# A transformer block with adaptive layer norm on 8 cores: TensorE turns the token rows and makes the modulation rows

## The chip, the cores and the metric

The kernel runs on the 8 cores of one Trainium2 chip. Every core runs the same program on its own data, and nothing is exchanged between cores. The metric is the device time in microseconds (us) of the slowest core. A core has the engines TensorE (PE in the profile, its weight loads PEld), VectorE (DVE), ScalarE (ACT), GpSimd (POOL) and SyncE (SP), which here only issues DMAs. Each engine runs its own instructions in order; semaphores tie them together.

## What is computed

One token sequence x of 2048 rows by 1024 goes through an attention part and a feed-forward part, each normalised and modulated by a conditioning vector c:

```python
mod = (silu(c) @ wmod).reshape(1, 6, 1, -1)      # c: 1 x 1024, wmod: 1024 x 6144
sa, ca, ga, sb, cb, gb = ...                     # six rows of 1024
ga, gb = sign(.) * max(abs(.), 0.25)
h = layernorm(x) * (1 + ca) + sa
x = x + ga * attention(h, Wq, Wk, Wv, Wo)        # 32 query heads of 32, 8 key heads, causal, rotary
h = layernorm(x) * (1 + cb) + sb
x = x + gb * ffn(h)                              # top-1 of 8 experts, rank 16
```

All of it is float32. The kernel keeps the precision by splitting each operand of the big products into a leading part of type float32r and the rest, and by adding three products (leading x leading, leading x rest, rest x leading).

## The kernel before

Each core makes the keys and values of all 2048 tokens and then the queries, attention and feed-forward of its own 256. `ca` must be known before the weights of keys and values can be scaled, `sa` before the bias rows can be made; the other four parts (`ga`, `gb`, `sb`, `cb`) are wanted only later.

**Modulation.** The matrix wmod lies in memory turned, so that one DMA of 512 KB brings 128 of its 6144 columns as partitions. VectorE multiplies each such tile with the vector silu(c), laid out on all partitions, and sums along the row (`modulate`, L759): 48 such instructions make 48 columns of `modulation`. Of these, 8 (`ca`) stand before everything, 8 (`sa`) come in the start, 3 behind them, then 6 per chunk, the rest among the queries, and 3 in steps 8, 9 and 10 of attention. The tiles go through a ring of three, loaded by SP (`load_mod`, L430).

**Chunks.** The tokens come in four chunks of 512. The chunk's rows arrive twice: by tokens (`x_rows`, L434, loaded by SP, for the layer norm statistics in `row_stats`, L788), and by columns (`x_t` into `raw_ring`, L1136, loaded by POOL), for the products. ScalarE copies a quarter of the turned chunk as leading part (`split_hi`, L585), GpSimd subtracts for the rest (`split_lo`, L1124). Both parts lie in `split_ring`, six quarters. On TensorE a chunk is: `values(n, j)` for the four tiles of tokens (24 products of 256 columns each), `keys(n+1)` (48 products of 512 columns, L1233), in the middle of it `turn_stats` (L1226, L1227: the statistics as rows), and `finish_keys`, which adds the bias rows. VectorE and GpSimd then rotate the keys (`rope_products` L850, `rotate` L1141), and SP stores them to memory (`store_split`, L449).

**Start.** TensorE spreads silu(c) (L1397), then makes keys(0), values(0,0) and values(0,1), the bias parts (L1204), turn_stats(0) and `finish_values(0, 0)` (L1257).

**Queries.** Four times `queries(u)`; their weights (`in_wq`) come through `raw_ring` as well (`load_raw`), and VectorE scales and splits them (L764). Between the products of the last two stand the first units of the scan for row maxima (`max_unit`, L1327 and L1330, taken by `take_max`, L872), which need `q_stack` and `k_stack` read back from memory. `order_queries(1)` waits for `q_stack` and stands on ScalarE ahead of `rope_hi(10)`.

**Attention.** Eight heads of 14 steps each. A step on TensorE is scores (L1347, L1351), maxima of later heads, values (L1370) and sums (L1385, L1390); ScalarE takes the exponential (L707), GpSimd adds (L1190). A list made by `steps_of_maxima` says which maxima units stand in which step; a unit uses bank 4 or 5 in turn and waits until VectorE has read the unit two before. The output weights are split along the way, and the projection (L1453) is done in the last head and behind it. Then comes the feed-forward part, in which `turn_rows` (L1488) turns 16 tiles of 128 by 128 by `nc.tensor.transpose`.

## Time and profile before

| what | value |
|---|---|
| median of 3 runs | 473.0 us (465.61 to 475.64) |
| the profiled execution | 465.13 us |
| its span, first to last instruction, slowest core | 463.3 us (the cores: 455.3 to 463.3) |
| PE, PEld, DVE, ACT, POOL busy | 374.9, 267.0, 310.1, 161.2, 202.6 us |
| DMA | 75.5 MB, mean 163 GB/s |

The rows below are from this one execution, on the core with the span of 463.3 us. What lies around the span is 465.13 - 463.3 = 1.8 us. A row of a timeline gives start, length, engine, line, operation, output<-inputs, count, and in square brackets the engine's idle time before it with what ended it. A busy share is no proof of a bound: the argument has to come from which wait ends last in each stage.

### The profile page before, as it was taken

Reading aid. Unit: us, or ns where it says so; the run is one execution under the profiler, and the core shown is the slowest. Engines: PE = TensorE matmul, PEld = TensorE weight load, DVE = VectorE, ACT = ScalarE, POOL = GpSimd, SP = SyncE. Lnnn points to the kernel's source line nnn. Section 1 sums busy time; section 2 is a strip of 40 time slices with the busy share of each in tenths; the row PEclk is TensorE's granted clock in tenths of the full one; section 3 lists DMA queues with packets and bytes.
Section 4 is the critical chain, followed back from the end, with each engine's and each line's share of the span. In section 5 each row is a group of like instructions: output and inputs, shape, how many; then the busy total and the mean of one; then the engine's idle time right before and its main releaser. Section 6 shows DMA issues by size and latency. Waiting matters only on the chain.

```text
span 463.3 us, 8371 instructions; the slowest of 8 cores (455.3 to 463.3 us)
## 1 busy us (share of the span) xinstructions
PE 374.9 (81%) x3369; PEld 267.0 (58%) x3369; DVE 310.1 (67%) x545; ACT 161.2 (35%) x273; POOL 202.6 (44%) x141
## 2 busy tenths in 40 slices
PE   3029444799939996999687987999999999989976
PEld 3028402678817962878364755565666656657864
DVE  2676643999759976967656678767676767610385
ACT  2141302052133052061411253555555555453221
POOL 1415600175327250252110086759586866886200
PEclk9999855699967998799987798999999999999998
DMA  7999996688878847679694214631505051010202
GB/s 172 294 298 301 260 278 186 220 290 251 220 262 243 269 153 265 180 226 286 175 266 106 92 46 97 195 87 64 150 2 149 12 139 48 4 48 0 93 0 91
DMA packets 29798, 75.50 MB, mean 163 GB/s; under 512 B 3632, under 2 KB 13120, under 8 KB 28864
## 3 DMA queue, kind: packets, MB, share of 16 engines
q1 hardware_dynamic: 27024, 65.02, 45.9%
q0 software_dynamic: 2736, 9.96, 8.9%
q8 instruction: 26, 0.43, 0.4%
q14 instruction: 12, 0.10, 0.1%
HBM read 67.59 MB, written 7.35 MB: 162 GB/s over the span
## 4 chain that ended last, share of the span: by engine, by line
PE 38%; DVE 10%; DMA 10%; POOL 4%; issue 3%; ACT 1%; SPq 1%; DVEq 0%; POOLq 0%; ACTq 0%
PE psum_banks L1327 10%; PE psum_banks L1370 7%; PE psum_banks L1347 7%; PE psum_banks L1453 5%; DMA raw_ring<-in_wq 4%; DVE products L759 3%; DMA q_stack<-q_split 2%; POOL prob_sums L1190 2%; DVE part_max L872 2%; PE psum_banks L1385 2%; DMA x_rows<-in_x_rows 2%; PE psum_banks L1330 2%; PE psum_banks L1233 1%; PE psum_banks L1351 1%; DMA wmod_ring<-in_wmod_t 1%
## 5 line engine op out<-in xcount | busy, mean ns | idle before, releaser
L872 DVE TENSOR_REDUCE part_max<-psum_banks 128x1 f32<-128x512 f32 x128 | 86.3, 686 | 35.8 <-PE psum_banks L1327 22.1
L707 ACT ACTIVATE probs<-psum_banks 128x1024 f32<-128x1024 f32 (+6 forms) x112 | 74.7, 686 | 93.8 <-PE psum_banks L1351 87.4
L759 DVE CUSTOM_DVE_ANT_0 products<-wmod_ring,c_rows 128x1024 f32<-128x1024 f32 x48 | 78.0, 1624 | 31.4 <-DMA wmod_ring<-in_wmod_t 27.1
L1327 PE MATMUL psum_banks<-k_stack,q_by_sub 96*128 96x512 f32 (+1 forms) x160 | 72.9, 473 | 14.3 <-DVE part_max L872 9.4
L1190 POOL TENSOR_TENSOR prob_sums<-prob_sums,probs 128x896 f32<-128x896 f32 (+4 forms) x40 | 76.1, 1903 | 6.0 <-POOL prob_sums L1190 0.4
L1233 PE MATMUL psum_banks<-split_ring,w_kv 128*128 128x512 f32 x192 | 49.7, 419 | 23.2 <-DVE w_kv L764 23.2
L1141 POOL TENSOR_TENSOR rotated<-c_wide 128x256 f32<-128x256 f32 x12 | 13.6, 1134 | 123.7 <-DVE c_wide L851 96.2
L1124 POOL TENSOR_TENSOR split_ring<-raw_ring,split_ring 128x1024 fp32r<-128x1024 f32 x16 | 40.4, 2526 | 49.7 <-ACT split_ring L585 49.6
L1347 PE MATMUL psum_banks<-q_stack,k_stack 97*128 97x512 f32 (+4 forms) x192 | 57.2, 365 | 2.0 <-ACT probs L707 2.0
L1233 PEld LDWEIGHTS psum_banks<-split_ring,w_kv 128*128 128x128 f32 x192 | 38.5, 204 | 33.0 <-issue 24.3
L1233 PE MATMUL psum_banks<-w_kv,split_ring 128*128 128x256 f32 x384 | 53.1, 298 | 0.0
L1233 PEld LDWEIGHTS psum_banks<-w_kv,split_ring 128*128 128x128 f32 x384 | 50.3, 204 | 3.7 <-issue 2.4
L1327 PEld LDWEIGHTS psum_banks<-k_stack,q_by_sub 96*128 96x128 f32 x160 | 32.1, 203 | 28.5 <-DVE part_max L872 20.0
L1370 PE MATMUL psum_banks<-probs,v_all 128*32 128x256 f32 (+15 forms) x1024 | 41.7, 286 | 0.0
L1347 PEld LDWEIGHTS psum_banks<-q_stack,k_stack 97*128 97x128 f32 x192 | 35.0, 194 | 9.7 <-issue 4.1
L888 DVE RECIPROCAL o_rec<-psum_banks 128x64 f32<-128x64 f32 x32 | 15.8, 526 | 26.3 <-PE psum_banks L1390 26.3
L621 ACT ACTIVATE rotated_hi<-rotated 128x512 fp32r<-128x512 f32 x12 | 7.6, 631 | 70.5 <-POOL rotated L1142 70.5
L1233 PE MATMUL psum_banks<-x_own,split_ring 128*128 128x256 f32 x192 | 30.3, 312 | 0.0
L1370 PEld LDWEIGHTS psum_banks<-probs,v_all 128*32 128x32 f32 x1024 | 23.1, 109 | 11.2 <-ACT probs L707 4.3
L1233 PEld LDWEIGHTS psum_banks<-x_own,split_ring 128*128 128x128 f32 x192 | 27.4, 213 | 3.4 <-issue 2.8
L1351 PE MATMUL psum_banks<-masks_bf 128*128 128x32 bf16 (+1 forms) x192 | 26.7, 191 | 0.0
L585 ACT ACTIVATE split_ring<-raw_ring 128x1024 fp32r<-128x1024 f32 x16 | 16.6, 1057 | 24.8 <-DMA raw_ring<-in_x_t 24.8
(144 smaller groups left out, 517.2 us busy)
## 6 DMA issues: line engine op xcount, KB each, us to landing
wmod_ring<-in_wmod_t SPq DMA_DIRECT2D x48, 512.0 KB, 7.2
raw_ring<-in_x_t POOLq DMA_DIRECT2D x16, 512.0 KB, 8.0
x_rows<-in_x_rows SPq DMA_DIRECT2D x16, 512.0 KB, 10.4
k_stack<-k_split SPq DMA_DIRECT2D x8, 512.0 KB, 5.3
wo_raw<-in_wo SPq DMA_DIRECT2D x8, 512.0 KB, 6.0
raw_ring<-in_wq SPq DMA_DIRECT2D x5, 512.0 KB, 7.4
v_all<-in_wkv SPq DMA_DIRECT2D x4, 512.0 KB, 10.6
trig<-in_trig SPq DMA_DIRECT2D x8, 256.0 KB, 8.5
```

Source lines behind the costliest of these rows:

```text
L585: nc.scalar.activation(split[:, q % SPLIT_RING, 0], raw[:, q % RAW_RING], ACT.Copy).then_inc(hi_done, 1)
L707: nc.scalar.activation(dst, src, ACT.Exp, scale=SCORE_SCALE).then_inc(prob_ready, 1)
L759: nc.vector.tensor_tensor_reduce(junk[:], wm[:, i % MOD_RING], c_bc[:], 1.0, 0.0, ALU.mult, ALU.add, accum_out=mod[:, m:m + 1]).then_inc(w ...
L872: ins = nc.vector.tensor_reduce(part_max[:, s, key:key + 1], bank, op=ALU.max, axis=AX.X)
L1124: nc.gpsimd.tensor_tensor(split[:, q % SPLIT_RING, 1], raw[:, q % RAW_RING], split[:, q % SPLIT_RING, 0].bitcast(F32), ALU.subtract).then_ ...
L1190: nc.gpsimd.tensor_tensor(acc[:, :, kb * OWNB:], first, tile(kb), ALU.add).then_inc(sum_added, 1)
L1233: last = nc.tensor.matmul(dst, lhs(l, kt), rhs(r, kt), start=first and i == 0, stop=False)
L1327: last = nc.tensor.matmul(bank[:, col:col + n], q_sub[g % 2][:, s], ks[v][0:STACK, key:key + n], start=True, stop=not diagonal)
L1347: nc.tensor.matmul(dst, ks[v][:, kb * P:(kb + 1) * P], qs[v][:, j:j + per_bank, OWN - w:], start=True, stop=False)
L1351: last = nc.tensor.matmul(dst, ident_b, mask, start=False, stop=True)
L1370: last = nc.tensor.matmul(psum[j * HD:(j + 1) * HD, bank, OWN - w:OWN], v_all[:, kb, g * HD:(g + 1) * HD], probs[:, t % NP, at + j * w:at ...
L1453: last = nc.tensor.matmul(psum[:, PROJ_BANK[t] + half], l[:, g, rows], r[:, g, cols], start=g == 0 and i == 0, stop=g == KVH - 1 and i == 2)
```

## The change

1. The second load of the tokens (`x_t`, 16 DMAs of 512 KB issued by POOL) goes. TensorE turns the token rows itself: `turn_rows_of(n, kts)` makes four transposes of 128x128 per tile of 128 columns into one of two banks (6, 7), 32 transposes a chunk, 128 in all. ScalarE copies the leading part out of the bank (`x_hi`), VectorE subtracts for the rest out of the bank (`x_lo`), in eight pieces a chunk each; GpSimd's `split_lo` goes. The turns of chunk n+1 stand between the values of chunk n and in keys(n+1). `x_rows` has room for 8 tiles in place of 3.
2. `modulate` goes, and `c_wide` with it. wmod lies in memory as 12 blocks of 2 MB, each half of one of the six parts. TensorE multiplies silu(c), padded to 32 columns, with a block: eight float32 products of 512 columns, spread over four column groups. VectorE copies the four partial rows (`late_row`, `first_row`), and four float32 products with a single moving column of ones turn and add them into four columns of `modulation`. The four blocks of `ca` and `sa` are made at the start (`first_row_product`, `first_columns`), the other eight in attention.
3. In attention these eight row units (steps 17, 23, 31, 37, 45, 51, 59, 65), eight column units (two steps later each), and the turn of the gates (step 43) enter the list of the maxima units and its turn of banks. ScalarE issues the loads of the eight blocks, the first two in step 6 behind `projections_over` (a wait for the last queries to be stored), each other two steps after the row unit that frees its room.
4. The order of the start: rows of chunk 0 are loaded first, then two blocks, the weights of keys and values, two blocks. On TensorE: the turns of chunk 0, turn_stats(0), two row products, their columns, keys(0), two row products, their columns, values(0,0), the bias parts. values(0,1) moves behind finish_keys(0). SP's `load_first(2)` and `load_first(3)` wait for the first and second row product.

The core of the diff:

```diff
+    def turn_rows_of(n, kts):
+        for kt in kts:
+            i = n * KT + kt
...
+            wait_past(pe, xlo_done, i - len(TURN_BANK) + 1)
+            for j in range(TPC):
+                src = x_nat[:, (n * TPC + j) % NAT_RING, kt * P:(kt + 1) * P]
+                last = nc.tensor.transpose(psum[:, TURN_BANK[kt % KPQ], j * P:(j + 1) * P], src, ident[:])
+            last.then_inc(x_turned, 1)
...
+    if g == ROW:
+        pe.wait_ge(c_pad_ready, 1)
+        pe.wait_ge(late_loaded[m % LATE_SLOTS], 16 * (m // LATE_SLOTS + 1))
+        for kk in range(KT):
+            col = kk % 4 * HD
+            last = nc.tensor.matmul(bank[col:col + HD], c_pad[:, kk], wm_late[:, m % LATE_SLOTS, kk], start=kk < 4, stop=kk >= KT - 4)
+        last.then_inc(max_ready, 1)
+        return
+    if g == COLUMN:
+        pe.wait_ge(rows_copied, m + 1)
+        for i in range(KT // 2):
+            last = nc.tensor.matmul(bank[:, i:i + 1], late_row[:, m % 2, i * P:(i + 1) * P], ones[:, 0:1], start=True, stop=True)
+        last.then_inc(max_ready, 1)
+        return
...
-    pe.wait_ge(cwide_ready, 1)
     pe.wait_ge(ident_in, 16)
-    for kk in range(KT):
-        last = nc.tensor.matmul(psum[:, 6 + kk // 4, ...], c_wide[:, kk], ident[:], start=True, stop=True)
-    last.then_inc(cps_ready, 1)
+    turn_rows_of(0, range(KT))
+    turn_stats(0)
+    pe.wait_ge(first_c_ready, 1)
+    first_row_product(0)
+    first_row_product(1)
+    pe.wait_ge(zeros_ready, 2)
+    first_columns(0)
+    first_columns(1)
     keys(0)
+    pe.wait_ge(ca_ready, 2)
+    first_row_product(2)
+    first_row_product(3)
+    first_columns(2)
+    first_columns(3)
+    pe.wait_ge(shift_ready, 2)
     values(0, 0)
-    values(0, 1)
...
+    if t in LATE_LOAD_AT:
+        if t == 6:
+            projections_over(act)
+        for j in LATE_LOAD_AT[t]:
+            load_late(j)
```

## Rows read from the trace of the kernel before

**Rows 1.** The page: busy totals, and the bytes moved in each of 40 slices of 11.6 us.

```profile
PE 374.9 (81%) x3369; PEld 267.0 (58%) x3369; DVE 310.1 (67%) x545; ACT 161.2 (35%) x273; POOL 202.6 (44%) x141
GB/s 172 294 298 301 260 278 186 220 290 251 220 262 243 269 153 265 180 226 286 175 266 106 92 46 97 195 87 64 150 2 149 12 139 48 4 48 0 93 0 91
```

**Rows 2.** Busy time of the engines by stage (columns named in the first row).

```profile
core 1: us, PE busy (x) PEld busy (x) DVE busy (x) ACT busy (x) POOL busy (x), PEclk, DMA share, GB/s
0.00:31.80 31.80, 3.79 (x16) 3.49 (x16) 16.17 (x23) 7.57 (x10) 8.78 (x13) 1.00 0.88 251
108.10:147.90 39.80, 31.85 (x168) 24.98 (x167) 31.62 (x51) 10.07 (x21) 18.92 (x15) 0.83 0.83 254
286.10:389.10 103.00, 99.07 (x1426) 63.90 (x1425) 72.69 (x125) 57.61 (x85) 74.04 (x46) 1.00 0.36 95
```

**Rows 3.** What VectorE waited for in the first 100 us (total, times, longest).

```profile
DVE products L759 <- DMA wmod_ring<-in_wmod_t: 21.7, 12, 5.8
```

**Rows 4.** Timeline of TensorE, start.

```profile
4.87 3.79 PE L1397 MATMUL psum_banks<-identity,c_wide 128*128 128x128 f32 x16 [4.87 <-DVE c_wide L905]
31.86 13.96 PE L1233 MATMUL psum_banks<-split_ring,w_kv 128*128 128x512 f32 x48 [23.21 <-DVE w_kv L764]
...
63.85 3.64 PE L1204 MATMUL psum_banks<-v_all,bias_weights 128*32 128x512 f32 x16 [12.28 <-DVE bias_weights L930]
...
84.37 1.22 PE L1257 MATMUL psum_banks<-stat_stack,bias_stack 6*128 6x512 f32 x2 [5.12 <-DVE stat_stack L821]
```

**Rows 5.** Timeline of TensorE: pieces of the chunks, and a stall in one.

```profile
99.62 0.38 PE L1226 MATMUL psum_banks<-identity,rstd_wide 128*128 128x128 f32 x2
...
102.44 5.73 PE L1233 MATMUL psum_banks<-split_ring,w_kv 128*128 128x512 f32 x24
...
118.87 3.13 PE L1233 MATMUL psum_banks<-w_kv,split_ring 128*128 128x256 f32 x24
...
122.24 5.73 PE L1233 MATMUL psum_banks<-split_ring,w_kv 128*128 128x512 f32 x24
135.92 0.79 PE L1226 MATMUL psum_banks<-identity,rstd_wide 128*128 128x128 f32 x2 [7.95 <-DVE rstd_wide L812]
...
140.91 7.02 PE L1233 MATMUL psum_banks<-split_ring,w_kv 128*128 128x512 f32 x24
...
185.70 1.22 PE L1257 MATMUL psum_banks<-stat_stack,bias_stack 6*128 6x512 f32 x2
```

**Rows 6.** Timeline of TensorE, feed-forward: transposes behind products, and behind a pause.

```profile
445.27 1.03 PE L1488 MATMUL psum_banks<-identity,x_normed 128*128 128x128 f32 x8
...
451.58 1.97 PE L1488 MATMUL psum_banks<-identity,x_normed 128*128 128x128 f32 x8 [2.22 <-DVE x_normed L1075]
```

**Rows 7.** Timeline of TensorE, attention: float32 products on four column groups.

```profile
291.09 0.62 PE L1390 MATMUL psum_banks<-prob_sums,ones_sum 128*32 128x256 f32 x8
```

**Rows 8.** Line L1226 from 99 to 103 us: weight loads, ns min/median/max.

```profile
L1226 PEld LDWEIGHTS psum_banks<-identity,rstd_wide x8: 186/188/189, 99.4 to 101.8; 128*128 128x128 f32 x8
```

**Rows 9.** The chain that ended last, among the queries: start, us, what.

```profile
204.56 7.39 DMA raw_ring<-in_wq
...
216.43 0.68 DVE c_wide L851
...
230.51 11.02 DMA q_stack<-q_split
...
243.16 0.69 DVE rotated_lo L856
```

**Rows 10.** What TensorE waited for from 263 to 290 us.

```profile
PE psum_banks L1327 <- DVE part_max L872: 3.6, 4, 1.8
```

**Rows 11.** Groups by line, shapes kept apart: count, busy us, mean ns, idle before.

```profile
L872 DVE TENSOR_REDUCE part_max<-psum_banks 128x1 f32<-128x512 f32 x128 | 86.3, 686 | 35.8 <-PE psum_banks L1327 22.1 <-PE psum_banks L1330 11.6
L759 DVE CUSTOM_DVE_ANT_0 products<-wmod_ring,c_rows 128x1024 f32<-128x1024 f32 x48 | 78.0, 1624 | 31.4 <-DMA wmod_ring<-in_wmod_t 27.1 <-issue 2.3
...
L604 ACT ACTIVATE bias_parts<-psum_banks 128x512 f32<-128x512 f32 x3 | 1.8, 590 | 13.1 <-PE psum_banks L1204 13.1
```

More of the change, by code:

```diff
@@ L1578, with wmod_units @@
     x = a["L0_attn_x"].reshape(T, D)
+    parts = a["L0_wmod"].reshape(P, KT, 6, 2, CH)
+    def wmod_units(chosen):
+        return np.stack([parts[:, :, part, half] for part in chosen for half in range(2)])
     shared = {
```

506 lines of the change are left out of this document (286 added, 220 removed).

## The prediction

> **What bounds the kernel now.** I read the page first: TensorE is busy for 374.9 of 463.3 us, and the DMA rates are near 300 GB/s for the first six slices only [rows 1]. So there is no single bound, and I cut the span into stages by TensorE's timeline.
>
> *Start, 0 to 84 us.* TensorE works 3.79 us in the first 31.8 and then begins keys(0) at 31.86. VectorE waits 21.7 us for tiles of wmod in the first 100 us, in 12 waits [rows 2 to 4]. The bytes bound this stage: 48 loads of wmod, two copies of the tokens and the weights all queue. `finish_values(0, 0)` starts at 84.37 us, behind the float32 row of statistics that VectorE had to fit between its `modulate` instructions [rows 4].
>
> *Chunks, 84.4 to 185.7 us.* `L1257` opens a new chunk at 84.37 and the last one at 185.70: 101.3 us for three chunks [rows 4, 5]. A chunk without stalls takes four values of 3.37 us (118.87 to 122.24), two halves of keys of 5.7 us, the turn of the statistics at 2.8 us (99.62 to 102.44) and about 0.7 us for the bias rows: 28.4 us [rows 5]. The stage from 108.1 to 147.9 lasts 39.8 us, with TensorE busy for 31.85 at a mean clock of 0.83; 7.95 us of it is one wait for the statistics, late because the rows were late in the DMA queue [rows 2, 5].
>
> *Queries, 185.7 to 263.1 us.* The chain of waits goes through transfers: 7.39 us for a quarter of Wq, then rope_products(8) only at about 216, then 11.02 us for the queries' read-back, and rope_lo(10) at 243.16 [rows 9].
>
> *Attention, 263.1 to 463.3 us.* From 286.1 to 389.1 us, five equal heads, TensorE is busy for 99.07 of 103.0 us at clock 1.00 [rows 2]. This is a true bound by TensorE: 0.8 us of slack per head. So the change takes bytes and VectorE work out of the part that waits for bytes, and puts TensorE work into the part that has no room for it.
>
> **The change, part by part.**
>
> *Turning a chunk.* The nearest row is L1488: 8 transposes in 1.03 us right behind products, and in 1.97 us behind a pause [rows 6]: 0.13 us each at 2.4 GHz, 0.25 at 1.2. A chunk needs 32, so 4.1 us, between 4.1 and 7.9. ScalarE's copies out of a bank cost 0.59 us each (L604) [rows 11], VectorE's about 0.69 (the same 512 elements out of a bank as L872 [rows 11]), so 8 of each add 4.7 and 5.5 us per chunk. VectorE loses 6 `modulate` of 1.62 us in exchange, 9.7 us [rows 11], and GpSimd its splits. Both engines stay near two thirds of a chunk of 33 us, so they hide. The Trainium skill (TensorE: Matmul & The Clock Gate, Part 4: PE-mode transpose) says a transpose in a kernel takes about 275 ns and does not count as activity for the clock. By 275 ns a chunk's turns would cost 8.8 us in place of 4.1; the trace disagrees on the price behind products, as the first row of L1488 shows, and is silent on many of them in a row.
>
> *Start.* The rows of chunk 0 come first: 2.1 MB, at the 172 GB/s of the first slice, land at about 12 us [rows 1]. Two blocks and Wk/Wv follow, 6.3 MB at 296 GB/s: `ca` is there at 27, all at 34 us. Now the bytes are no longer late; the chain on TensorE is. The turns of chunk 0 alternate two banks; one piece costs four transposes at 1.2 GHz (1.0), the copy 0.6, the subtraction 0.7 and three handovers of about 0.1, so 2.6 us for each bank, 1.3 per piece: the last is split at 12 + 8 x 1.3 + 1 = 23.5. The norm follows: about 3.5 us, 27. turn_stats(0), all in line before the row products: 5.0 us at 1.2 GHz (135.92 to 140.91), 2.8 at 2.4 [rows 5]; I take 4.3: 31.3. A row product has 16 records. The same shape took 3.64 us at half clock (L1204) [rows 4], half of it is 1.8; and 8 records of half the length 0.62 [rows 7], four times that is 2.5. I take 2.0, ends 1.8 and 3.6. A set of columns is 8 full weight loads of 0.188 us [rows 8], 1.5; above, 16 small float32 records in 3.79 us at the start are 1.9 for 8 [rows 4]. I take 1.6. Two rows, two columns and 2.1 for the scales and the first split of weights: 31.3 + 4.0 + 3.2 + 2.1 = 40.6 for the start of keys(0), 9 us later than now. keys(0) takes 11.5 at full clock: 52. Two rows and columns 7.2, the shift 0.7, values(0,0) 3.4, bias parts 2.0 and the pick chain (copy 0.6, pick 1.0, copy 0.6, two on VectorE 1.2) 3.6: 69. So the opening of the first chunk falls from 84.4 to 69: -15.5. With all of it at 1.2 GHz it would be 78, with full clock throughout 64.
>
> *Chunks.* 28.4 + 4.1 + 0.5 for four more handovers = 33.0. The first has its first two turns behind it but values(0,1) in it now: 33.0 - 1.0 - 3.4 = 28.6. Sum 28.6 + 33 + 33 + 3.1 for three parts of Wq, which now are there in time: 97.7 against 101.3: -3.6. That is small, since the new work fills the holes that the missing bytes leave.
>
> *Queries.* No wmod tile (7 loads in this stretch) queues ahead of Wq and the read-back, and no `modulate` stands between the splits. The wait of 7.39 us hides behind queries(0) of the same length, so rope_products(8) runs right behind it; the 11.02 us should fall to about 5.5. I count -9.5 for the end of the stage, ends -4 and -14.
>
> *Attention.* Eight row units of 2.0 and eight column units of 1.6 us: 28.8 us in four heads that have 4 x 0.8 = 3.1 us of slack. VectorE gets 8 copies of 0.69, against 72.69 busy of 103.0 us [rows 2], hidden. Of the slack I let 1.3 be used: +27.5. Ends: 8 x (1.8 + 1.5) - 3.1 = +23, and 8 x (2.5 + 1.9) = +35. In the first head TensorE waits 3.6 us for VectorE [rows 10], mostly behind three `modulate`; that goes. In its place ScalarE stands in step 6 until the last queries are stored and holds back the exponentials of step 7: 2 to 4 us. I take the two as even. The loads of 2 MB are issued ten steps ahead and are hidden.
>
> *Sum.* -15.5 - 3.6 - 9.5 + 27.5 = -1.1: a span of about 462 us, 464 with the 1.8 around it. The runs' median lies 8 above the profiled execution, and the lowest run at it; I put the forecast at 465.
>
> **The rivals.**
>
> *A: the late rows cost what the start gives (forecast).* 465, own range 456 to 474.
>
> *B: the front gains whole, attention pays its lower end.* The start at 64 (-20.4), the queries at -14, attention +23: with the chunks -15, 450. For it speaks that three stages wait for bytes now. Against it: the new start is a serial chain across three engines, and TensorE in attention has next to no slack.
>
> *C: the clock (slower).* Place: the start and the chunks' turns. The start's rows show TensorE at 1.2 GHz prices after idling (3.79 us for 16 small records) [rows 4], and the long wait at 124 us brought 1.2 GHz for the turn after it [rows 5]. If the short pieces of the start keep the clock at 1.2 GHz, the opening comes at 78 (+9); if turns bring it down in chunks too, 96 x 0.12 = +11 and some products beside them. Together 465 + 20 = 485; the first half alone gives 474. It decides from about 10 us on. The rule on transposes of the Trainium skill (TensorE: Matmul & The Clock Gate, Part 4) would bring about exactly this. Against it: products surround every turn in the chunks.
>
> *D: attention at its upper end (slower).* Row and column units each drain the array and hold the bank that the next maxima want: 4.4 us a pair, +35: 473.
>
> *E: the transfers were hidden anyway.* The start's wmod waits would be no gain if the statistics set 84.37. They do end last there, but behind the same queue [rows 3, 4]; little chance.
>
> **How the numbers follow.** A 0.45, B 0.25, C 0.15, D 0.12, E 0.03 (475). The measurement of this kernel tells about 2% from no change, that is 9 us around 465. A lies nearly all within; B faster for the most part; C, D and E split between within and slower. Faster 0.28, same 0.46, slower 0.26. The range for 8 in 10 goes from B's 449 to 482, short of C's end; A's own is 456 to 474.
>
> **What would show it.** keys(0) starting at about 41 and the first L1257 (its new line) at about 69; chunk openings 33 us apart with TensorE never idle for over 1 us and a clock of 1.00; scores of step 0 near 233; then heads 1 to 4 of 27 us each in place of 20.6, with row units near 2.0 and column units near 1.6 us. The forecast is wrong if the opening is not below 76, if openings lie over 36 us apart, or if heads 1 to 4 are under 26 or over 29 us.

## The result, and the profile after

The changed kernel takes 489.9 us (median of 4 runs, 488.26 to 502.5), the kernel before beside it 469.3 us (464.31 to 475.64). The ratio is 1.052, with a 95% interval of 1.046 to 1.059: slower by 5%. The forecast was 465 us, with a range of 449 to 482. The profiled execution took 488.26 us, with a span of 486.2 on its slowest core; the others lie between 476.2 and 481.6, while before all eight lay between 455.3 and 463.3. Some executions have the cores of a die at a lower granted clock and take some per cent longer, and the ratios leave them out: for two runs of the table below too few others are left for a ratio, and the profile of e4_behind_wo is of such an execution.

The page of the kernel after, beside [rows 1]; slices are now 12.2 us:

```profile
span 486.2 us, 9070 instructions; the slowest of 8 cores (476.2 to 486.2 us)
PE 426.2 (88%) x3769; PEld 297.2 (61%) x3769; DVE 255.0 (52%) x504; ACT 163.2 (34%) x288; POOL 143.3 (29%) x108
PEclk9998998999999999977996576999999999979998
GB/s 221 329 167 288 327 139 81 161 218 76 42 63 28 23 173 121 180 228 24 1 196 290 180 70 104 279 210 216 258 233 187 2 143 41 6 46 1 88 1 88
q10 hardware_dynamic: 1152, 16.78, 10.1%
wmod_late<-in_wmod_late ACTq DMA_DIRECT2D x8, 2048.0 KB, 10.5
```

TensorE has 51 us more work, VectorE 55 less. The bytes have changed places: slices 10 to 14 (109 to 170 us) hold no more than 76 GB/s, and slices 21 to 31 (244 to 378 us), in attention, hold the 16.8 MB of ScalarE's own queue. The clock row has a hole at slices 22 to 25, from 255 to 304 us.

TensorE's timeline after, the answers to [rows 4, 5]:

```profile
41.41 12.72 PE L1284 MATMUL psum_banks<-split_ring,w_kv 128*128 128x512 f32 x48 [3.23 <-DVE w_kv L815]
54.06 3.64 PE L1489 MATMUL psum_banks<-wmod_first,bias_weights 128*32 128x512 f32 x32
57.63 1.95 PE L1496 MATMUL psum_banks<-ones_sum,first_rows 128*128 128x1 f32 x16
...
100.12 0.73 PE L1323 MATMUL psum_banks<-stat_stack,bias_stack 6*128 6x512 f32 x2
100.77 1.09 PE L1300 MATMUL psum_banks<-identity,x_rows 128*128 128x128 f32 x8
...
131.70 0.73 PE L1323 MATMUL psum_banks<-stat_stack,bias_stack 6*128 6x512 f32 x2
...
165.13 0.73 PE L1323 MATMUL psum_banks<-stat_stack,bias_stack 6*128 6x512 f32 x2
...
236.09 0.73 PE L1438 MATMUL psum_banks<-q_stack,k_stack 97*128 97x512 f32 x2
```

The first chunk opens at 68.92, the others 31.2, 31.6 and 33.4 us apart, and the first score comes at 236.09 in place of 263.12. So the front of the kernel gained 27.0 us, and attention with the tail grew from 200.2 to 250.1, by 49.9: the sum is the 22.9 us between the two spans. Of the 49.9 us the forecast had 27.5.

Busy time by stage after, columns as in [rows 2]: two chunks, the two halves of the first head and what follows it, then heads 2, 3 and 4 (counted from 0):

```profile
100.10:131.70 31.60, 31.60 (x199) 26.53 (x198) 18.57 (x43) 9.46 (x24) 2.87 (x4) 1.00 0.37 101
131.70:165.10 33.40, 33.40 (x211) 26.92 (x210) 18.57 (x43) 11.91 (x28) 2.88 (x4) 1.00 0.17 51
236.10:261.00 24.90, 18.61 (x183) 11.71 (x183) 15.23 (x26) 10.71 (x16) 13.66 (x11) 0.98 0.51 164
261.00:295.00 34.00, 25.73 (x231) 13.80 (x230) 10.41 (x19) 8.96 (x11) 13.91 (x8) 0.60 0.58 172
311.30:339.00 27.70, 26.51 (x354) 15.60 (x346) 17.24 (x39) 12.01 (x18) 14.68 (x9) 1.00 0.66 214
339.00:366.20 27.20, 26.04 (x353) 15.51 (x342) 16.22 (x30) 11.52 (x17) 14.69 (x9) 1.00 0.79 247
366.20:393.40 27.20, 26.03 (x347) 15.49 (x338) 17.06 (x31) 11.66 (x18) 14.69 (x9) 1.00 0.37 94
```

Read it from both ends. The chunks are bound by TensorE without a gap at full clock, and there VectorE, the DMA engines and GpSimd have the idle time. Heads 2 to 4 are bound by TensorE too, 26.0 of 27.2 us, as the forecast has them. The stretch from 236 to 295 us is neither: TensorE is busy for 44 of 59 us, and its granted clock has a mean of 0.60 in the second part.

The chain that ended last, in this stretch (start, us, what), and what ScalarE and TensorE waited for from 236 to 312 us (total, times, longest):

```profile
247.75 0.28 DVE neg_max L934
248.12 0.65 SPq L515
...
252.06 0.44 SPq L571
252.55 0.91 SPq L572
253.50 18.71 DMA wo_raw<-in_wo
...
273.20 1.01 ACT probs L760
274.26 1.11 PE psum_banks L1438 x2
```

```profile
ACT wo_hi_first L777 <- DMA wo_raw<-in_wo: 16.7, 1, 16.7
...
PE psum_banks L1438 <- ACT probs L760: 7.8, 1, 7.8
PE psum_banks L1438 <- DMA q_stack<-neg_max: 5.0, 1, 5.0
```

ScalarE issues the first two late loads, 4 MB, at 247.45 us. From then on 512 KB of output weights take 18.7 us, and the rows of maxima, 1 KB each, come 5.0 us late for head 1's scores. ScalarE has the copy `wo_hi(0)` (L777) in its queue at step 13 and stands in it for 16.7 us; the exponentials of steps 14 and 15 are behind it. In the kernel before, nothing of the kind is among ScalarE's waits in that head.

The diff holds one more thing that bears on this wait and that no term of the forecast covers. SyncE now issues the loads of `down` and `up` (L571, L572, 544 and 512 KB) ahead of Wo; before, they stood behind it (core 1):

```profile
277.78 0.55 SPq L551 DMA_DIRECT2D wo_raw<-in_wo  x1
...
288.12 0.45 SPq L559 DMA_DIRECT2D down<-in_down  x1
```

There Wo was issued 14.7 us behind the first score and took 5.0 us to land (4.1 to 5.4 on the eight cores); after, on the slowest core, it is issued 17.4 us behind the first score.

The pieces that the forecast had priced, on TensorE's timeline:

```profile
280.56 3.48 PE L1396 MATMUL psum_banks<-wmod_late,bias_weights 128*32 128x512 f32 x16
287.17 1.05 PE L1402 MATMUL psum_banks<-ones_sum,late_rows 128*128 128x1 f32 x8
...
313.35 1.92 PE L1396 MATMUL psum_banks<-wmod_late,bias_weights 128*32 128x512 f32 x16
```

A row unit takes 1.92 us at full clock, a column unit 1.05. The first row unit, 3.48 us, lies nearly all in a stretch of half clock; the second began at 296.51 and took 3.64 us in another:

```profile
259.90:283.70 23.80, 15.34 (x146) 7.99 (x146) 4.15 (x6) 4.61 (x5) 7.49 (x5) 0.50 0.63 185
283.70:290.50 6.80, 6.40 (x65) 3.97 (x61) 4.23 (x9) 3.35 (x5) 5.87 (x4) 1.00 0.21 67
290.50:300.80 10.30, 10.24 (x48) 4.13 (x48) 4.32 (x8) 1.96 (x4) 1.27 (x2) 0.50 0.50 161
```

### The profile page after: what moved, and what is told of

Same layout as the page of the kernel before. It is cut to its first block, busy times and chain, and to the rows that moved or that the text cites. A ratio compares the mean times of both kernels' runs of the same rounds, so it can differ in the third digit from the quotient of the medians.

```text
span 486.2 us, 9070 instructions; the slowest of 8 cores (476.2 to 486.2 us)
## 1 busy us (share of the span) xinstructions
PE 426.2 (88%) x3769; PEld 297.2 (61%) x3769; DVE 255.0 (52%) x504; ACT 163.2 (34%) x288; POOL 143.3 (29%) x108
## 4 chain that ended last, share of the span: by engine, by line
PE 72%; DVE 9%; DMA 8%; issue 3%; POOL 3%; ACT 2%; SPq 2%; ACTq 0%; POOLq 0%; DVEq 0%
PE psum_banks L1284 21%; PE psum_banks L1418 9%; PE psum_banks L1438 7%; PE psum_banks L1461 7%; PE psum_banks L1567 5%; DMA wo_raw<-in_wo 4%; PE psum_banks L1396 4%; PE psum_banks L1300 4%; DVE part_max L941 3%; POOL prob_sums L1239 2%; PE psum_banks L1476 2%; DMA x_rows<-in_x_rows 2%; PE psum_banks L1489 2%; DMA q_split<-rotated_lo 2%; PE psum_banks L1402 2%
## 5 line engine op out<-in xcount | busy, mean ns | idle before, releaser
L1418 PE MATMUL psum_banks<-k_stack,q_by_sub 96*128 96x512 f32 (+1 forms) x160 | 75.0, 486 | 10.5 <-DVE part_max L941 4.6
L1239 POOL TENSOR_TENSOR prob_sums<-prob_sums,probs 128x896 f32<-128x896 f32 (+4 forms) x40 | 74.1, 1851 | 6.2 <-ACT probs L760 0.9
L1438 PE MATMUL psum_banks<-q_stack,k_stack 97*128 97x512 f32 (+4 forms) x192 | 61.9, 391 | 14.0 <-ACT probs L760 9.0
L1193 POOL TENSOR_TENSOR rotated<-by_trig 128x256 f32<-128x256 f32 x12 | 9.4, 786 | 211.0 <-DVE by_trig L902 182.4
L1284 PE MATMUL psum_banks<-w_kv,split_ring 128*128 128x256 f32 x384 | 50.9, 290 | 0.3 <-DVE modulation L1025 0.3
L1284 PEld LDWEIGHTS psum_banks<-w_kv,split_ring 128*128 128x128 f32 x384 | 47.9, 195 | 2.2 <-issue 1.2
L1418 PEld LDWEIGHTS psum_banks<-k_stack,q_by_sub 96*128 96x128 f32 x160 | 33.2, 209 | 24.7 <-DVE part_max L941 12.2
L1300 PE MATMUL psum_banks<-identity,x_rows 128*128 128x128 f32 x128 | 21.4, 321 | 16.2 <-DMA x_rows<-in_x_rows 12.3
L623 ACT ACTIVATE split_ring<-psum_banks 128x512 fp32r<-128x512 f32 x32 | 17.8, 595 | 36.8 <-PE psum_banks L1300 36.4
L909 DVE TENSOR_TENSOR split_ring<-psum_banks,split_ring 128x512 fp32r<-128x512 f32 x32 | 20.9, 684 | 17.4 <-ACT split_ring L623 17.3
L1300 PEld LDWEIGHTS psum_banks<-identity,x_rows 128*128 128x128 f32 x128 | 16.8, 163 | 20.7 <-issue 13.8
L1284 PEld LDWEIGHTS psum_banks<-x_own,split_ring 128*128 128x128 f32 x192 | 27.3, 212 | 3.5 <-issue 2.8
L1442 PE MATMUL psum_banks<-masks_bf 128*128 128x32 bf16 (+1 forms) x192 | 27.2, 194 | 0.0
## 6 DMA issues: line engine op xcount, KB each, us to landing
wmod_late<-in_wmod_late ACTq DMA_DIRECT2D x8, 2048.0 KB, 10.5
x_rows<-in_x_rows SPq DMA_DIRECT2D x16, 512.0 KB, 13.7
```

The source lines that it names most:

```text
L909: nc.vector.tensor_tensor(split_tile(q, 1, k), psum[:, TURN_BANK[k]], split_tile(q, 0, k).bitcast(F32), ALU.subtract).then_inc(xlo_done, 1)
L1239: nc.gpsimd.tensor_tensor(acc[:, :, kb * OWNB:], first, tile(kb), ALU.add).then_inc(sum_added, 1)
L1284: last = nc.tensor.matmul(dst, lhs(l, kt), rhs(r, kt), start=first and i == 0, stop=False)
L1300: last = nc.tensor.transpose(psum[:, TURN_BANK[kt % KPQ], j * P:(j + 1) * P], src, ident[:])
L1418: last = nc.tensor.matmul(bank[:, col:col + n], q_sub[g % 2][:, s], ks[v][0:STACK, key:key + n], start=True, stop=not diagonal)
L1438: nc.tensor.matmul(dst, ks[v][:, kb * P:(kb + 1) * P], qs[v][:, j:j + per_bank, OWN - w:], start=True, stop=False)
```

## The experiments

The theory after this reading: the attention's loss is two separate things, TensorE's units and a stall that the late loads cause. Rival: it is one thing, the units fill TensorE so that any small wait shows. The table gives every run by its parts, in us, named by its label: the median over the eight cores of the profiled execution, worked out from each core's timeline (a head is taken to end where its `weigh_sums` products begin, L1390 before and L1481 after; sums over heads add these medians).

| run | first score | head 0 | head 1 | heads 2, 3, 4 | span, median core (slowest) | ratio, 95% interval |
|---|---|---|---|---|---|---|
| before | 255.7 | 29.4 | 20.5 | 20.5, 20.5, 20.5 | 458.2 (463.3) | 1 |
| after | 234.8 | 40.8 | 29.0 | 27.7, 27.2, 27.2 | 478.7 (486.2) | 1.052, 1.046 to 1.059 |
| e1_eighth_loads | 236.4 | 28.6 | 29.9 | 27.7, 27.3, 27.2 | 470.0 (474.3) | 1.023, 1.012 to 1.033 |
| e2_no_units | 234.9 | 39.6 | 21.4 | 26.3, 20.5, 28.3 | 463.8 (477.7) | none |
| e5_no_units_eighth_loads | 235.4 | 30.5 | 21.9 | 21.9, 20.5, 20.8 | 442.1 (448.2) | 0.951, 0.942 to 0.961 |
| e3_short_lines | 235.1 | 42.5 | 29.4 | 27.7, 27.2, 27.3 | 483.4 (487.4) | 1.051, 1.040 to 1.063 |
| e4_behind_wo | 236.8 | 29.2 | 34.8 | 27.7, 27.3, 27.9 | 477.1 (497.6) | 1.037, 1.021 to 1.053 |
| e7_spread_loads | 235.6 | 36.4 | 30.9 | 28.2, 27.2, 27.2 | 478.4 (486.3) | 1.032, 1.023 to 1.041 |
| e9_wo_later | 236.5 | 30.0 | 33.6 | 27.7, 27.3, 27.3 | 475.6 (483.0) | 1.031, 1.025 to 1.036 |
| e10_wo_and_loads_later | 236.0 | 24.9 | 40.3 | 27.7, 27.2, 27.7 | 476.4 (483.9) | 1.034, 1.028 to 1.039 |
| e13_wo_off_pool | 236.5 | 31.5 | 37.3 | 38.0, 29.2, 27.2 | 490.7 (497.8) | 1.071, 1.058 to 1.084 |
| e15_rows_first | 235.6 | 29.9 | 31.6 | 30.0, 28.6, 27.3 | 473.7 (477.3) | 1.019, 1.009 to 1.029 |
| e6_vector_columns | 238.8 | 29.5 | 22.1 | 20.5, 20.5, 20.5 | 443.1 (450.4) | 0.955, 0.944 to 0.965 |
| e6_again, the same kernel | 237.9 | 29.9 | 22.0 | 20.5, 20.5, 20.5 | 440.5 (446.8) | 0.966, 0.947 to 0.984 |
| e8_five_slots | 236.5 | 28.6 | 23.8 | 20.5, 20.5, 20.5 | 440.9 (444.5) | 0.957, 0.947 to 0.967 |
| e11_five_slots_wo_later | 234.8 | 23.7 | 28.2 | 20.5, 20.5, 20.5 | 437.9 (445.2) | 0.948, 0.943 to 0.954 |
| e12_five_slots_wo_off_pool | 237.5 | 23.7 | 29.0 | 27.4, 20.5, 20.5 | 448.0 (454.6) | none |
| e14_five_slots_rows_first | 236.2 | 23.7 | 21.4 | 26.5, 21.1, 20.5 | 442.1 (444.6) | 0.952, 0.944 to 0.959 |

For scale: the profiled execution lies 2 us over its span, and the ratios compare whole executions on the slowest core.

### The two causes apart

**Fewer bytes, all units.** Edit:

```diff
-act.dma_start(wm_late[:, j % LATE_SLOTS], io["wmod_late"][j])
+act.dma_start(wm_late[:, j % LATE_SLOTS, 0], io["wmod_late"][j][:, 0])
```

> The changed kernel with each of the eight blocks of wmod in attention cut to an eighth: one 256 KB load in place of 2 MB, and all eight products of a row unit read that part, so TensorE, VectorE and the order of the units are as in the changed kernel, and the late modulation is not the true one. Theory T (the two 2 MB loads issued in step 6 crowd out the 1 KB rows of maxima and the load of Wo, and TensorE stands 5.0 and 7.8 us and falls to 1.2 GHz): both waits go, head 0 and 1 lose 15 to 20 us, span 466 to 471. Rival U (all of the loss in attention is TensorE's own work in the row and column units): no change, 484 to 488.

Measured: head 0 at 28.6 us on the median core, as before the change, and the others as in the changed kernel; ratio 1.023. The large stall hangs on the bytes. Heads 0 and 1 together lose 11.3 us, not the expected 15 to 20. What is left of the stall is ScalarE's wait for Wo, 2.5 to 7.6 us on the eight cores (13.3 to 18.3 in the changed kernel). From the first score to the end are 470.0 - 236.4 = 233.6 us, against 202.5 before: 31.1 more, for the units and this rest. The span of the median core fits the expectation (466 to 471), that of the slowest is 3 us over it.

**All bytes, no units.** Each load waits for the one two before it in place of its row product:

```diff
-            if t in ROW_AT:
-                todo.insert(at, (ROW, ROW_AT.index(t)))
-            if t - COLUMN_LAG in ROW_AT:
-                todo.insert(at, (COLUMN, ROW_AT.index(t - COLUMN_LAG)))
```

> The changed kernel without the row and column units (no products, no copies; the late columns of the modulation are filled with those of the attention scale, so the result is not the true one); all eight 2 MB loads stay in their steps. T: heads 2 to 4 come back to 20.5 us, which is 4 x 6.9 = 27 us for four heads, but the waits of 5.0 and 7.8 us at the change of head 0 to 1 stay: span 456 to 460. Rival U: attention is back at the 200 us of the kernel before, span 436 to 440.

Measured: head 1 is back at 21.4, but head 0 stays at 39.6, and heads 2 and 4 take 26.3 and 28.3 us. So the stall of head 0 needs no unit: the rival, that the units are needed for it, falls. The span missed its 456 to 460, with 463.8 on the median core and 477.7 on the slowest, and the miss teaches something. Without the units the heads are shorter and the same 16.8 MB fall more closely; on core 0, in head 4, ScalarE waits 3.8 us for a transfer of queries and TensorE 4.34 us behind it, at 363.31 us. In heads of 20.5 us two late loads per head are no longer hidden.

**Neither.** Both edits together.

> Left out: the eight row units and the eight column units of the attention, and seven eighths of each late load (256 KB each in place of 2 MB), so the four late parts of the modulation are stand-ins. Everything else is the changed kernel. If the changed kernel's loss in the attention is the sum of two things, the TensorE units (28.8 us by the forecast) and the stall behind the 2 MB loads (some 12 us in the first head), nothing else of it remains here: the first head takes 27 to 29 us, each of the next four 20.5 us, the attention with its tail 200 to 203 us as in the kernel before, and the span is 436 to 441 us, since the front ends 27 us earlier. If a part of the loss has another cause (another order of the attention's loads, the output weights kept in two halves, the opening of the first head), heads 1 to 4 stay over 21.5 us or the first over 31, and the span is 445 us or more.

Measured: 442.1 us on the median core and 448.2 on the slowest, ratio 0.951. Heads 1 and 2 at 21.9 are 0.4 over the mark set for another cause, and the slowest core is 3 us over it. The four kernels give the parts, from the first score to the end on the median core: 206.7 us with neither, 233.6 with the units, 228.9 with the bytes, 243.9 with both, and 202.5 before. The units alone cost 26.9 us, the bytes alone 22.2, both 37.2: the two do not add up, which fits that longer heads hide a part of the transfers. A rest of 4.2 us belongs to neither. In head 0 ScalarE still waits for Wo with both taken away, up to 9.3 us (core 7), where it did not wait at all before:

```profile
ACT wo_hi_first L774 <- DMA wo_raw<-in_wo: 9.3, 1, 9.3
```

Here Wo takes 7.4 to 12.8 us to land on the eight cores, in the kernel before 4.1 to 5.4. The loads of `down` and `up` that now stand ahead of it would explain that, and so might other differences in what is in flight there; no run put them back, so this part of the cause is not shown.

The front's gain is real and is worth 5% of the whole when attention is left alone.

### What about the loads stalls the first head

**Shorter lines.** The same 2 MB in lines of 2 KB in place of 16 KB, from a turned layout of the input:

```diff
-io["wmod_late"][j]
+io["wmod_late"][j].rearrange("k p n -> p k n")
```

> The changed kernel with the late blocks laid out in memory so that each 2 MB load is made of lines of 2 KB in place of 16 KB per partition; bytes, steps and queue are the same. If the other transfers lose because the rings take turns packet by packet and the late packets are long (14.5 KB on average against 2.3 KB on the other ring), the Wo load lands in under 12 us in place of 18.7 and the span falls by 8 to 15 us, 471 to 478. If they lose because of the bytes ahead of them alone, 484 to 489.

Measured: 1.051 and 42.5 us for head 0; no better. Wo takes 17.9 to 23.8 us on the eight cores, where the expectation had under 12, and 16.2 to 20.1 in the changed kernel. The Trainium skill (DMA: Bandwidth & Descriptors, Queues, rings and completion order) says that each DMA engine goes round the queues that have work for it and switches only behind a whole packet of descriptors. If long packets were what held the others back, shorter lines would have helped; in this run they did not. The length of the lines is not the cause.

**In another order.** The first two late loads go into SyncE's queue right behind the first slice of Wo, and ScalarE's wait for the last queries moves from step 6 to step 13:

```diff
+                if g == 0:
+                    for j in range(LATE_SLOTS):
+                        sp.dma_start(wm_late[:, j % LATE_SLOTS], io["wmod_late"][j])
```

> The changed kernel with the first two 2 MB loads issued by SP right behind the load of Wo for head 0, on SP's ring, in place of ScalarE's step 6. T: the rows of maxima and Wo go first and both waits go (-13 us and the half clock behind them), but row units 0 and 1 or the read-back of keys for head 3, queued behind 4 MB, may now wait for a few us: span 466 to 476. Rival U: no change, 484 to 488.

Measured: head 0 at 29.2, and head 1 at 34.8 in place of 29.0; the expectation of 466 to 476 was missed, with 477.1 us on the median core, and 482.4 and 480.0 on the slowest cores of two other executions. On core 4 ScalarE waits in head 1 for the queries that now are read back behind the 4 MB, and TensorE for ScalarE; on core 5 TensorE stands there for 8.9 us:

```profile
281.18 0.77 PE L1421 MATMUL psum_banks<-k_stack,q_by_sub 96*128 96x512 f32 x1 [2.34 <-ACT q_by_sub L675]
ACT q_by_sub L675 <- DMA q_stack<-q_split: 1.8, 1, 1.8
```

The stall moved: of the 11.6 us that head 0 wins, head 1 gives 5.8 back.

**Spread.** Each load in eight pieces of 256 KB, one per step from step 6, two per step later:

```diff
+        at = 6 + j * KT + kk if j < LATE_SLOTS else ROW_AT[j - LATE_SLOTS] + 2 + kk // 2
+        LATE_LOAD_AT.setdefault(at, []).append((j, kk))
```

> The changed kernel with all its units and all 16.8 MB of late loads, each cut into eight loads of 256 KB: one piece per step from step 6 to step 21 for the first two, two pieces per step for the others. If the burst of 4 MB in step 6 is the cause of the stall in the first head (the output weights and the 1 KB rows of maxima wait behind it), the first head is back at 27 to 30 us and the second stays at 28 to 31, the attention is 12 us shorter and the span is 470 to 475 us, ratio 1.01 to 1.03. If the volume counts and not the burst, the first two heads together keep over 68 us (after: 69 to 75 in sum), and the span is 480 us or more. If the ring of ScalarE's loads as such delays the others, likewise.

Measured: head 0 at 36.4, the first two heads 67.3 in sum against 69.8; the median core keeps its 478.4, though the ratio, 1.032, lies below the 1.052 of the changed kernel. So the burst is a small part of it, and most is the volume in this stretch. That the loads are in ScalarE's queue is not separated from it by this run. On core 7:

```profile
ACT wo_hi_first L781 <- DMA wo_raw<-in_wo: 13.3, 1, 13.3
```

### Who passes the wait on

Nothing needs the first slice of Wo before the last head. It is only where three engines' queues have it.

**ScalarE's copy later**, after step 18 in place of 13:

```diff
-WO_AT, WO_FIRST = 11, 13
+WO_AT, WO_FIRST = 11, NU + 4
```

> The changed kernel, but ScalarE takes the first slice of the output weights (the copy that rounds it, which waits for wo_raw) after step 18 in place of step 13; nothing needs that slice before the last head. Theory: the stall in the first head is an engine held by a load, ScalarE waits 16.7 us for wo_raw behind the 4 MB of late loads, and the exponentials of steps 14 and 15 stand behind it in its queue. Then the 7.8 us wait of TensorE for the probabilities goes, with part of the slow stretch after it; the 5.0 us wait for the 1 KB rows of maxima stays. First head 30 to 35 us on the cores (37.5 to 42.6 in the changed kernel), span 474 to 480 us, ratio 1.01 to 1.035. Rival, the exchange of bytes as such (the key and query stacks of later heads come late too): the wait moves on to a later step, the first two heads together stay at 69 us or more and the span is 483 us or more.

Measured: the wait for the probabilities is gone, head 0 is 30.0, and head 1 grows by 4.6 to 33.6: 63.6 in sum, 6.2 won of 11.4. Ratio 1.031, as expected; the slowest core, 483.0 us, is 3 over the expectation.

**And the late loads from step 9**, behind the rows of maxima in time:

```diff
-LATE_LOAD_AT = {6: [0, 1], ...}
+LATE_LOAD_AT = {9: [0, 1], ...}
```

> As the run with the output weights taken after step 18, and the first two late loads are issued after step 9 in place of step 6, behind the 1 KB rows of maxima in time. If the two waits of the first head (7.8 us for the probabilities, 5.0 us for the rows of maxima) are all that the change's loads cost, both are gone: first head 28 to 31 us, heads 1 to 4 at 27 to 30, span 466 to 472 us, ratio 0.99 to 1.015, which is the forecast of the units alone. Rival: the later loads come late for the first row unit in step 17 or hold up the stacks of head 3, and the second head grows by what the first gains; then 474 us or more.

Measured: head 0 at 24.9, less than in any kernel so far, and head 1 at 40.3. Two waits of 5.3 and 4.6 us on core 1, for the queries that ScalarE rearranges, and again behind ScalarE's wait for Wo (6.9 us):

```profile
PE psum_banks L1419 <- ACT q_by_sub L672: 5.3, 1, 5.3
PE psum_banks L1439 <- ACT probs L760: 4.6, 1, 4.6
```

The rival of this run's expectation held: what the first head gains the second pays.

### A version that leaves attention alone

The windows above show where the 32 late columns have room: each chunk has 12 us or more of idle VectorE and a DMA share of 0.17 to 0.42. This kernel keeps the turning of the rows and the start, and makes the other columns by the products of the kernel before, 2 ahead of the chunks, 9 in each of three and 3 in the last, written in place over their own tile:

```diff
+                    modulate(3)
                     x_lo(n + 1, 6)
                     x_lo(n + 1, 7)
+                    modulate(3)
...
                     scale_trig(2 * n + 3)
+                    modulate(3)
```

> Keeps the change's turning of the token rows and its start with attention's own scale and shift from TensorE. The other 32 columns of the modulation are made as in the kernel before, one product and sum over 128x1024 by VectorE each, but all before the first score: 2 ahead of the first chunk, 9 in each of the first three chunks, 3 in the last, in gaps in which VectorE waits there; the attention has no row unit, no column unit and no late load. Theory of the two causes: the chunks have 12 us of idle VectorE and little DMA work each, 9 products of 1.23 us fit (11 us), so the chunks stay at 31 to 34 us and at worst grow by 2 us each; the attention is back at 200 to 203 us; span 436 to 446 us, ratio 0.93 to 0.96 to the kernel before, faster than both. Rival: VectorE's products delay the splits and the rotary products on which TensorE waits; then each of the three chunks grows by 4 us or more and the span is over 450 us.

Measured: ratio 0.955 (0.944 to 0.965), and in a second set of runs on another chip, e6_again, 0.966 (0.947 to 0.984), where 0.945 to 0.965 had been expected; head 0 is 29.5 us and all from head 2 on 20.5. The slowest core's 450.4 us are 4 over the expected span. On core 0 the third chunk stalled, since VectorE waited for tiles:

```profile
DVE raw_ring L840 <- DMA raw_ring<-in_wmod_t: 11.8, 7, 5.6
```

**Five slots** for these tiles, two of them in the part of `v_all` not yet written:

```diff
-COL_SLOT = [i % 3 if i < COLS_RAW else 3 + (i - COLS_RAW) % 4 ...]
+FIRST_SLOTS, THEN_SLOTS = [0, 1, 2, 7, 8], [3, 4, 5, 6, 7]
```

> As the run with VectorE's columns ahead of the attention, but five slots for the 512 KB loads of the columns in place of three and four (two of them in the part of v_all that is not yet written). In that run VectorE waited 11.8 us for these loads on core 0, and the chunks took 35.2, 32.0 and 37.5 us there. If these waits are what lengthened the chunks, they take 33 to 35 us each with five slots, the first score comes 2 to 4 us earlier and the span is 440 to 446 us, ratio 0.935 to 0.95. If the waits come from the bytes (241 GB/s over the chunks on that core, against 0.17 to 0.42 of the engines' time before) more slots change nothing: 447 us or more.

Measured, on the slowest core: one wait of 6.9 us ahead of the first chunk is left, and the chunks last as long as without any product in them, 31.6 and 33.4 us, with VectorE busy for 29 to 31 of them:

```profile
102.70:134.30 31.60, 31.60 (x199) 26.55 (x198) 29.16 (x62) 9.35 (x24) 2.86 (x4) 1.00 0.73 233
134.30:167.70 33.40, 33.40 (x211) 26.93 (x210) 30.78 (x64) 11.81 (x28) 2.86 (x4) 1.00 0.86 260
```

The 18 products of 1.22 us in these two chunks cost nothing there. The whole run is not told from the one before it (0.957 against 0.955 and 0.966): the slowest core is 2 us shorter than in e6_again, on the same chip, and the median core is not. The expected ratio, at most 0.95, was missed.

**With ScalarE's copy of Wo later**, the same edit of `WO_FIRST` as above.

> The kernel with VectorE's columns ahead of the attention and five slots, and ScalarE takes the first slice of the output weights after step 18. There too ScalarE waits 4.0 to 6.6 us for wo_raw in the first head and TensorE 3.2 to 5.8 us behind it. With that wait gone the first head takes 24 to 27 us (26.5 to 30.9 before) and the span is 434 to 441 us, ratio 0.93 to 0.95, the fastest of all. If the wait only moves (the second head over 24 us), the span stays at 442 us or more.

Measured: head 0 falls from 28.6 to 23.7 us, on nearly every core, and head 1 grows from 23.8 to 28.2: of 4.9 us won 4.4 come back, which is what the expectation had for a wait that only moves. The ratio, 0.948 (0.943 to 0.954), with 445.8 us the lowest median of the study, is not told from 0.957; of the 3.0 us by which the median core's span is shorter, 1.7 stand ahead of the first score. How it came back is plain on core 5:

```profile
POOL wo_lo_first L1288 <- ACT wo_hi_first L808: 13.2, 2, 9.7
...
ACT probs L795 <- POOL prob_sums L1282: 3.8, 1, 3.8
...
PE psum_banks L1441 <- issue: 4.2, 1, 4.2
```

GpSimd takes the rest of the slice (`wo_lo`) ahead of head 1's sums and so waits for ScalarE's copy; ScalarE waits for the sums; TensorE stands for 4.2 us.

**GpSimd's part behind the sums**, in this kernel and in the changed one:

```diff
+WO_HI_AT = {NU + 4: 0, 2 * NU + 1: 1, **{g * NU + 11: g for g in range(2, KVH)}}
+WO_LO_AFTER = {0: [], 1: [0], 2: [1, 2], **{g: [g] for g in range(3, KVH)}}
```

> The five-slot kernel with the first slice of the output weights after step 18, and GpSimd takes the rest of that slice behind the sums of the second head, not ahead of them (the second slice follows in the third head, from the third on all is as before). In the run without this, GpSimd waited 9.7 us for the slice, ScalarE 3.8 us for the sums and TensorE stood 4.2 us in the second head. If that is the chain, the first head stays at 23.7 us, the second goes from 26.7 to 28.6 down to 21 to 24.5, and the span is 431 to 440 us, ratio 0.93 to 0.945. If the second head stays at 26 us or more, something else holds it, and the span is as in the run before this, 437.9 us on the median core.

> The changed kernel with all its units and late loads, the first slice of the output weights after step 18, and GpSimd's part of it behind the sums of the second head. The run without this had 30.0 and 33.6 us in the first two heads on the median core. If GpSimd's wait is what lengthened the second head, it takes 28 to 30 us, the attention is within 4 us of the forecast's units alone, and the median core's span is 470 to 473 us, ratio 1.005 to 1.025. If it is the bytes of the late loads, the second head stays over 32 us and the median core at 475 us or more.

Measured: both slower, 448.0 and 490.7 us on the median core (against 437.9 and 475.6), with a ratio of 1.071 for the second; both expectations missed. GpSimd's and ScalarE's waits in head 1 are gone, and SyncE, which loads the next slice once `wo_lo` has freed the buffer, now stands there, with the rows of maxima behind it (core 4 of the first run):

```profile
SPq L610 <- POOL wo_lo_first L1290: 40.6, 3, 21.2
...
PE psum_banks L1463 <- DMA q_stack<-neg_max: 7.9, 2, 4.3
```

**The rows of maxima ahead of that wait**, by one moved line in SyncE's order:

```diff
+                if g in (1, 2):
+                    maxima_row(g + 1)
                 wait_past(sp, wo_lo_ready, g)
```

> The five-slot kernel with the first slice of the output weights after step 18 and GpSimd's part behind the sums, and SyncE issues the rows of maxima of heads 2 and 3 ahead of its wait for the weights' buffer. Without this the second and third heads took 29.0 and 27.3 us on the median core. If SyncE's queue is all that held them, they are at 21 to 23 and 20.5 to 21.5 us, the median core's span is 430 to 436 us and the ratio 0.925 to 0.945. If the rows still come late, the third head stays over 24 us and the median core at 440 us or more.

> The changed kernel with the same three edits and all its late loads. Without the last one its first three heads took 31.5, 37.3 and 37.9 us on the median core. If only SyncE's queue held them, the third is back at 27.7 us and the second at 28 to 30, the median core's span is 468 to 473 us, ratio 1.0 to 1.025. If the late loads hold the rows or the stacks as such, the second head stays over 32 us and the median core at 475 us or more.

Measured: head 1 falls to 21.4 us in the first, as expected, but head 2 takes 26.5, not 20.5 to 21.5: on core 3 ScalarE now waits 6.9 us for a later slice of Wo that came late in turn, and TensorE 4.3 behind it. The ratio, 0.952, is not told from the 0.948 above. The changed kernel gains most from it, 1.019 (1.009 to 1.029), with 473.7 us on the median core, 5 less than it had; its first three heads are 91.5 against 97.5. The expected 28 to 30 and 27.7 us for heads 1 and 2 were missed (31.6 and 30.0): on core 3 TensorE still waits 5.1 us for rows of maxima. The kernel is still about 2% slower than the kernel before.

## Why the prediction was wrong

**The step that failed** is the sentence "The loads of 2 MB are issued ten steps ahead and are hidden". They were there in time for their own reader, the row unit, and that was all that was looked at. What they did to the transfers beside them was put at nothing: 512 KB of Wo took 18.7 us in place of 5.0, and rows of 1 KB came 5.0 us late. The expected wait list of head 0 had ScalarE for 2 to 4 us in step 6; it stood for 16.7 in step 13. Head 0 grew by 11.4 us on the median core where the sum has it even, and on the slowest core head 1 by 13.7 in place of some 7. That the bytes do most of this, and not the units, the runs without the one or the other show; that the wait reaches TensorE through ScalarE's queue, the later copy shows. In the median core's terms attention grew by 41.4 us where the sum has 27.5: the units 26.9, the bytes on top of them 10.3, and 4.2 that were there with neither, of which the sum has nothing either. The clock is a part of it: a mean of 0.60 over 34 us, and two row units of 3.48 and 3.64 us in place of 1.92. The Trainium skill (DMA: Bandwidth & Descriptors, Issuing engines are not separate DMA queues) says that transfers issued by different engines run on the same 16 DMA engines and interleave; the trace agrees, with the 18.7 us of a transfer from SyncE's queue while 4 MB from ScalarE's were in flight. To see it ahead of the chip one had to ask, for each of the 8 loads, who else is in transit.

**Start.** Named 40.6 for keys(0) and 69 for the first opening; 41.41 and 68.92 measured. A row product was priced at 2.0 and took 1.82 at full clock (3.64 for two), a set of columns at 1.6 and took 0.98 (1.95 for two). But the first two row products took 5.8 us together, and the turns of chunk 0 had 1.94 to 1.97 us for 8, the half-clock price of [rows 6], though the windows there give 1.00 as granted clock. So the first half of rival C, short pieces at half price in the start, did happen, but only up to about 34 us, and the cheaper columns and later rows made up for it: that both marks were met within 1 us is in part luck. The rate near 300 GB/s that the forecast reads off the first six slices holds for four of them [rows 1]; the first has 172, the fifth 260, and slices 9 and 19 come near it too.

**Chunks.** 97.7 forecast, 96.2 measured, at 31.2, 31.6 and 33.4. Turns of 8 in 1.09 us, clock 1.00 throughout the last two. In the first chunk TensorE stood once for 2.1 us, the mean granted clock is 0.95 and the turns behind the wait took 1.73. So rival C's second half, a clock lowered by the turns in the chunks, did not come true. The Trainium skill (TensorE: Matmul & The Clock Gate, Part 4: PE-mode transpose) has about 275 ns for a transpose in a kernel and says that it doesn't count as activity; by that figure a chunk's turns would be an estimated 8.8 us. The trace has 4 x 1.09 = 4.4, with the engine never idle in the last two chunks and its clock at 1.00. VectorE was busy for 0.59 of the 31.6 us chunk and ScalarE for 0.30, not both for near two thirds.

**Queries.** -9.5 forecast; from the last opening to the first score 77.4 before and 71.0 after, -6.4. The size was off by 3 us. The front as a whole: -28.6 forecast, -27.0 on the slowest cores. On the median cores it is -20.9, as the kernel before had its cores spread from 252 to 263 us there and the forecast was made on the latest one; a part of the gain was only this core's.

**Attention's units.** 3.6 us a pair were priced (28.8 for eight) less 1.3 of slack, 27.5; heads 1 to 4 grew by 8.5, 7.2, 6.7 and 6.7 on the median cores, 29.1, the first of them on some cores with half clock in it. The run with and without units, both with an eighth of the loads, has 26.9 for them. Yet the units themselves take 1.92 + 1.05 = 3.0 us a pair, and in heads 2 to 4 a pair adds 20.6 / 6 = 3.4: the column was priced half as much again, and nearly 0.5 us a pair that stand between the instructions were not priced. The two errors nearly cancel, so the size was met by luck. Rival D (attention at +35 by the units) did not come true. "Heads 1 to 4 of 27 us each" held for heads 2 to 4 (27.7, 27.2, 27.2); head 1 took 29.0, and 34.3 on the slowest core, where over 29 was named as a sign of being wrong.

**The range.** Its upper end, 482, came from the clock and from rival D, and the transfers were in no rival except that the old ones might be hidden anyway. A rival "the moved bytes delay their neighbours" would have had a place in the profile of before: in attention the DMA share was 0.36 [rows 2], but one slice there, at 290 to 301 us, has 195 GB/s [rows 1]: the first head is the busy one, with Wo, `down`, `up` and the next stacks in transit, and the change puts 4 MB on top.

Open: what moving `down` and `up` ahead of Wo costs, as every changed kernel has them there. What share of the transfers' delay comes from other cores' loads, as all eight issue their 4 MB at the same step; no run had the cores at different steps. Whether a fourth move of Wo would end the chain of moves in the fastest kernel; its last gain (head 0 and 1 at 45.1 in sum with the rows first, 51.9 without) was given back in head 2.

## What to carry to other kernels

A load that is early enough for its reader is not yet free: list every transfer, the small ones above all, that is in flight with it, and what stands behind each reader in its in-order queue. When such a wait is moved, it can go to the next queue that has the same datum in it (here ScalarE, GpSimd, SyncE, ScalarE again), so look at all its readers at once, or take the bytes away. Two costs found apart need not add up: here 26.9 and 22.2 us gave 37.2. And work that one engine has no room for belongs in the stage where another engine and the DMA are idle: the kernel with the late columns made in attention is 1.052 of the kernel before, the one with the same columns and bytes in the chunks 0.955 to 0.966, near the 0.951 of the kernel with neither.

## What the runs showed of the hardware

A 2 MB load took a median of 10.5 us from issue to landing, and 1 KB transfers of another queue issued 0.7 to 4 us behind two of these landed so late that their reader waited 5.0 us; cutting the lines from 16 to 2 KB changed nothing (42.5 against 40.8 us for the head).

VectorE's product and sum over 128x1024 had a mean of 1.62 us in the kernel before [rows 11]; with the same shape, written in place, all 32 took 1.217 to 1.228 us in the five-slot kernel. There GpSimd works 2.9 us in a chunk, and 18.9 us in the stretch of [rows 2]. The mean hides two kinds: half of the 48 took 1.226 us or less, single ones up to 3.7. On core 1 before, all 14 that took over 1.3 us ran beside an arithmetic instruction of GpSimd (10 of them beside `split_lo`), and none of the 26 that ran beside none did; the other seven cores show the same. That GpSimd's work holds VectorE's product up would fit; 7 to 10 products per core ran beside GpSimd and stayed short, and no run varied this alone.

Half clock came back without a long pause: on the slowest core the granted clock was 0.50 from 259.9 to 283.7 us, with two waits of 5.0 and 7.8 us before and in this stretch, then 1.00 for 6.8 us, and 0.50 again from 290.5 to 300.8, though TensorE had been busy for 6.40 of the 6.8 us between and had no single pause over 0.4 us there. A row unit in that second stretch took 3.64 us in place of 1.92.
